# Rotated queries moved between partitions by transfers, one rotary score product for both halves, and two sets of row numbers in the expert stage

## What was changed

In the score stage:
- VectorE's cos and sin products and GpSimd's sum and difference stay as they are, but GpSimd writes them to a buffer of its own, and four transfers per pair of tensors (64 partitions x 512 numbers each) lay them out again, so that the 64 rows of each of two heads lie across the 128 partitions. `krz` and `qr` become single tensors, and the rotary score products of a tile are 2 x 4 of 256 columns.
- Rotary keys are transposed once per tile and not twice.
- The query latents go raw through transposes and products; their RMS factor multiplies the scores in the instruction that adds the mask. Only the key-value part is scaled on the latents.
- The order changes: the query transposes and the score products of the previous group stand between the latent products, the key-value transposes come after ten heads, and the spacing of rotary queries among the heads becomes 2, 4, 4, 6 in place of 4, 4, 4, 4. ScalarE, VectorE and the transfer queue follow.

In the expert stage the row numbers of gathers and adds have two buffers each; the numbers of the next turn and its first gather are issued before the targets of this one, and the copies wait for the transfers of two turns before.

```diff
--- before.py
+++ after.py
@@ -692,10 +693,11 @@
     kprod = [sb(f"ls_kprod{i}", [P, TG, RH], F32) for i in range(4)]
     cqT = [sb(f"ls_cqT{i}", [P, QC, GW], F32R) for i in range(2)]
     nkvT = sb("ls_nkvT", [P, GW], F32)
-    krz = [sb(f"ls_krz{i}", [P, HJ, GW], F32) for i in range(2)]
-    qr = [sb(f"ls_qr{i}", [P, NH // HJ, GW], F32) for i in range(2)]
+    krep = sb("ls_krep", [P, TG, 2, HALVES, RH], F32)
+    krz = sb("ls_krz", [P, HALVES, GW], F32)
     rot = [sb(f"ls_rot{i}", [P, GW], F32) for i in range(4)]
-    krep = [r[:, :].rearrange("p (t j r) -> p t j r", t=TG, j=HJ) for r in rot[0:2]]
+    turned = [[sb(f"ls_turned{i}{half}", [P, GW], F32) for half in range(2)] for i in range(2)]
+    qr = sb("ls_qr", [P, NH // HALVES, GW], F32)
     qa = sb("ls_qa", [P, NH, GW], F32)
     sc = sb("ls_sc", [P, 2, NH, S], F32)
     ex = sb("ls_ex", [P, 2, NH, S], F32)
@@ -718,19 +720,20 @@
 
 
     wdq_st, wdk_st = qa[:, :, 0:QR], qa[:, :, QR:QR + KVR]
-    wrope_st = qr[0][:, :, :].rearrange("p a b -> p (a b)").rearrange("p (c n) -> p c n", c=QC)
-    wc_st = qr[1][:, :, 0:CW]
+    wrope_st = qr[:, 0:HC, :].rearrange("p a b -> p (a b)").rearrange("p (c n) -> p c n", c=QC)
+    wc_st = qr[:, HC:2 * HC, 0:CW]
 
     ring = [pb(f"ls_ring{i}", [P, H], F32) for i in range(4)]
     s_ps = [pb(f"ls_s{i}", [P, H], F32) for i in range(2)]
     spare = [pb(f"ls_spare{i}", [P, H], F32) for i in range(2)]
     qa_ps = [ring[3], ring[0], spare[0], spare[1]]
-    kr_ps = [ring[3], spare[0]]
+    kr_ps = spare[0]
+    kv_ps = s_ps[0]
     fold_ps = [spare[0], spare[1], s_ps[0], s_ps[1]]
 
     names = """const_in wc_in wdq_in wrope_in nkv_out probs_out0 probs_out1 zeroed wc_hi wc_lo wrope_hi wrope_lo
         wabs_mm wabs_hi wabs_lo moments stats xn xT_mm xT_hi xT_lo c_mm c_sq c_raw c_ready cq_T nkv_T kr_T cq_hi cq_lo
-        nkv_sb kr_sb rope_mm rope_prod rope_sb qa_mm qa_sb s_mm s_out s_masked s_max s_sub s_exp s_sum s_rec s_prob pT p_hi p_lo
+        nkv_sb kr_sb rope_mm rope_prod rope_sb q_moved0 q_moved1 qa_mm qa_sb s_mm s_out s_masked s_max s_sub s_exp s_sum s_rec s_prob pT p_hi p_lo
         ln_step rms_step key_step settled""".split()
     s = {n: sem("ls_" + n) for n in names}
     s["x_in"] = carried["x1_in"]
@@ -762,13 +765,36 @@
                 sp.wait_ge(s["c_ready"], g + 1)
                 sp.dma_start(group_of(nkv_v, g), craw[:, :, QR:QR + KVR]).then_inc(s["nkv_out"], 16)
 
-            def probs(g):
-                for t in range(TG):
-                    n = g * TG + t
-                    sp.wait_ge(s["p_lo"], n + 2)
-                    for part, dram in zip(parts, probs_dram):
-                        dst = dram[n] if isinstance(n, int) else dram[bass.ds(n, 1)].rearrange("a p n -> p (a n)")
-                        sp.dma_start(dst, part[:, t % 2, :].bitcast(F32)).then_inc(s[f"probs_out{t % 2}"], 16)
+            def probs(g, t):
+                n = g * TG + t
+                sp.wait_ge(s["p_lo"], n + 2)
+                for part, dram in zip(parts, probs_dram):
+                    dst = dram[n] if isinstance(n, int) else dram[bass.ds(n, 1)].rearrange("a p n -> p (a n)")
+                    sp.dma_start(dst, part[:, t % 2, :].bitcast(F32)).then_inc(s[f"probs_out{t % 2}"], 16)
+
+            def move(g, i):
+
+                sp.wait_ge(s["rope_sb"], g * 4 + i + 1)
+                for half in range(2):
+                    for pair in range(2):
+                        sp.dma_start(qr[half * 64:half * 64 + 64, 2 * i + pair, :],
+                                     turned[i % 2][half][pair * 64:pair * 64 + 64, :]).then_inc(s[f"q_moved{i % 2}"], 16)
+
+            def body(g, back, ahead):
+                if ahead:
+                    loads(g + 1)
+                if back:
+                    probs(g - 1, 0)
+                move(g, 0)
+                if back:
+                    probs(g - 1, 1)
+                    probs(g - 1, 2)
+                move(g, 1)
+                if back:
+                    probs(g - 1, 3)
+                stores(g)
+                move(g, 2)
+                move(g, 3)
 
             sp.dma_start(const[:, :], d["const"][:, 0:C_COUNT]).then_inc(s["const_in"], 16)
             sp.dma_start(qscale[:, :], d["q_scale"]).then_inc(s["const_in"], 16)
@@ -777,34 +803,33 @@
             sp.dma_start(wdk_st, d["ls_WdkT"]).then_inc(s["wdq_in"], 16)
             sp.dma_start(wc_st, d["ls_Wc"]).then_inc(s["wc_in"], 16)
             sp.dma_start(wrope_st, d["ls_Wrope"]).then_inc(s["wrope_in"], 16)
-            loads(1)
-            stores(0)
+            body(0, False, True)
             with sp.Fori(1, G - 1) as g:
-                loads(g + 1)
-                stores(g)
-                probs(g - 1)
-            stores(G - 1)
-            probs(G - 2)
+                body(g, True, True)
+            body(G - 1, True, False)
 
             sp.wait_ge(s["xT_mm"], G * TG)
             sp.dma_start(value_weights(front), d["lv_WdvT"]).then_inc(carried["wdv_in"], 16)
             sp.wait_ge(s["xn"], G * TG)
             sp.dma_start(front[0][:, :, :], d["lv_Wo"][:, 0:TG, :]).then_inc(carried["wo_in0"], 16)
-            probs(G - 1)
+            for t in range(TG):
+                probs(G - 1, t)
             sp.wait_ge(s["nkv_out"], G * 16)
             for i in range(2):
                 sp.wait_ge(s[f"probs_out{i}"], (NT // 2 + 1) * 32)
 
         @block.gpsimd
         def _(pool):
-            for i in range(2):
-                nc.gpsimd.memset(krz[i][:, :, :], 0.0).then_inc(s["zeroed"], 1)
+            nc.gpsimd.memset(krz[:, :, :], 0.0).then_inc(s["zeroed"], 1)
 
             def rotate(g, i):
 
                 pool.wait_ge(s["rope_prod"], g * 4 + i + 1)
-                nc.gpsimd.tensor_tensor(qr[0][:, i, :], rot[0][:, :], rot[1][:, :], ALU.subtract)
-                nc.gpsimd.tensor_tensor(qr[1][:, i, :], rot[2][:, :], rot[3][:, :], ALU.add).then_inc(s["rope_sb"], 1)
+
+                if not (first(g) and i < 2):
+                    pool.wait_ge(s[f"q_moved{i % 2}"], (g * 2 + i // 2) * 64)
+                nc.gpsimd.tensor_tensor(turned[i % 2][0][:, :], rot[0][:, :], rot[1][:, :], ALU.subtract)
+                nc.gpsimd.tensor_tensor(turned[i % 2][1][:, :], rot[2][:, :], rot[3][:, :], ALU.add).then_inc(s["rope_sb"], 1)
 
             def subtract(g, t):
                 pool.wait_ge(s["s_max"], g * TG + t + 1)
@@ -885,6 +910,39 @@
                     nc.scalar.activation(wrope[0][:, c, :], wrope_st[:, c, :], ACT.Copy,
                                          scale=qscale[:, c:c + 1]).then_inc(s["wrope_hi"], 1)
 
+            def latent_copy(g, t):
+                act.wait_ge(s["c_mm"], g * TG + t + 1)
+                if t == 0 and not first(g):
+
+                    act.wait_ge(s["nkv_T"], g)
+                    act.wait_ge(s["nkv_out"], g * 16)
+                nc.scalar.copy(craw[:, t, :], ring[t][:, 0:CW]).then_inc(s["c_raw"], 1)
+
+            def latent_squares(g, t):
+                act.wait_ge(s["c_raw"], g * TG + t + 1)
+                for n, (a, z) in enumerate(((0, QR), (QR, QR + KVR))):
+
+                    if not (first(g) and t == 0 and n == 0):
+                        act.wait_ge(s["c_sq"], (g * TG + t) * 2 + n)
+                    nc.scalar.activation(squares[:, 0:z - a], craw[:, t, a:z], ACT.Square,
+                                         accum_out=sumsq[:, n, t:t + 1]).then_inc(s["c_sq"], 1)
+
+            def query_high(g, n):
+                act.wait_ge(s["cq_T"], g * 2 + n + 1)
+                tok = slice(n * 2 * P, (n + 1) * 2 * P)
+                nc.scalar.copy(cqT[0][:, :, tok],
+                               ring[n][:, :].rearrange("p (t c q) -> p c t q", t=2, c=QC)).then_inc(s["cq_hi"], 1)
+
+            def rope_keys(g):
+                if first(g):
+                    act.wait_ge(s["zeroed"], 1)
+                act.wait_ge(s["kr_T"], g + 1)
+                for j in range(HALVES):
+                    for half in range(2):
+                        rows = slice(half * 64 + j * RH, half * 64 + (j + 1) * RH)
+                        last = nc.scalar.copy(krz[rows, j, :], kr_ps[rows, :])
+                last.then_inc(s["kr_sb"], 1)
+
             def body(g, back, ahead):
                 for t in range(TG):
                     act.wait_ge(s["xT_mm"], g * TG + t + 1)
@@ -892,51 +950,35 @@
                                    ring[t][:, :].rearrange("p (c q) -> p c q", c=HC)).then_inc(s["xT_hi"], 1)
                 if first(g):
                     weights_high()
+                latent_copy(g, 0)
                 if back:
                     exponent(g - 1, 0)
-                for t in range(TG):
-                    act.wait_ge(s["c_mm"], g * TG + t + 1)
-                    if t == 0 and not first(g):
-
-                        act.wait_ge(s["kr_T"], g * 2)
-                        act.wait_ge(s["nkv_out"], g * 16)
-                    for n, (a, z) in enumerate(((0, QR), (QR, QR + KVR))):
-
```

(281 more changed lines are left out.)

3 lines of the change are left out of this document (2 added, 1 removed).

## What the kernel has to compute

```python
# second layer, on the normalised x (S = 32 here: each sequence attends to itself)
norm_q = rmsnorm(x @ W_cq, q_scale)                     # 256 wide
q_nope = (norm_q @ W_dq_nope).reshape(B, S, NH, 128)    # NH = 16 heads
q_rope = (norm_q @ W_dq_rope).reshape(B, S, NH, 64)
norm_kv = rmsnorm(x @ W_ckv, kv_scale)                  # 128 wide
k_nope = (norm_kv @ W_dk_nope).reshape(B, S, NH, 128)
k_rope = (x @ W_krope).reshape(B, S, 1, 64)
q_rope = apply_rope_single(q_rope, cos, sin)            # x1*c - x2*s, x1*s + x2*c
k_rope = apply_rope_single(k_rope, cos, sin) / NH
scores = jnp.einsum('bhqd,bhkd->bhqk', concat(q_nope, q_rope), concat(k_nope, k_rope)) * scale
attn = softmax(where(causal, scores, -1e9))

# third layer, after an rmsnorm
topv, topi = jax.lax.top_k(softmax(h @ router_w), 2)    # weights divided by their sum
moe = sum over the two experts of topv * (silu(h @ w_gate[e]) * (h @ w_up[e])) @ w_down[e]
```

## Where the time went without the edit

| what | value |
|---|---|
| time, median of 3 runs | 2080.14 us (2078.71 to 2081.51) |
| time of the profiled execution, and its span | 2078.36 us, 2076.5 us |
| busy over the span: PE, PEld, DVE, ACT, POOL | 87%, 67%, 51%, 40%, 24% |
| score stage, 450 to 886 us: PE, DVE, ACT, POOL busy; granted clock | 416.8, 300.3, 207.4, 140.6 us; 1.00 |
| expert stage, 1632 to 2076 us: PE, DVE, ACT, POOL busy; granted clock | 386.2, 110.2, 118.9, 188.9 us; 0.97 |
| rotary product on VectorE, L1066, 128x512 | 676 ns each, 128 of them |
| rotation's sum on GpSimd, L806, 128x512 | 1376 ns each |
| store of a 256 KB tile of probabilities, issue to landing | 2.1 us median |
| matmul steps of a head's or rotary query product (L113 to L115) | 0.227 us apart, 6 per head, 12 per pair of rotary products |

### Profiler output for the unedited kernel

One profiled execution on the slowest core, in us unless ns is written; L12 is line 12 of the kernel. 1 busy time (PEld: TensorE's weight loads), 2 busy tenths in 40 slices (PEclk: granted clock), 3 DMA queues, 4 the chain that ended last, 5 costly groups with the idle time before them and its releaser, 6 DMA issues. The chain is left out here.

```text
span 2076.5 us, 33633 instructions
## 1 busy us (share of the span) xinstructions
PE 1810.3 (87%) x11572; PEld 1390.1 (67%) x11573; DVE 1055.8 (51%) x2197; ACT 823.9 (40%) x1471; POOL 500.3 (24%) x432
## 2 busy tenths in 40 slices
PE   5999998599999999959999999999842798899885
PEld 4777775587777778727777777877632565566653
DVE  6776774447776666764444345344349422222221
ACT  5776674445545545342332232232134132222221
POOL 4222321023332233310000000000015244444443
PEclk9999999899999999979999999999976899999998
DMA  3221231401111111263343344144042244544443
GB/s 127 76 82 66 78 114 56 133 22 66 45 56 56 45 66 40 87 202 82 87 113 97 77 117 117 38 117 118 21 181 118 56 87 85 90 85 88 91 86 61
DMA packets 95422, 178.08 MB, mean 86 GB/s; under 512 B 8976, under 2 KB 28176, under 8 KB 92944
## 3 DMA queue, kind: packets, MB, share of 16 engines
q1 hardware_dynamic: 79248, 139.73, 21.0%
q0 software_dynamic: 16128, 37.76, 10.0%
HBM read 114.02 MB, written 63.44 MB: 85 GB/s over the span
## 5 line engine op out<-in xcount | busy, mean ns | idle before, releaser
L1588 DVE TENSOR_TENSOR lv_oT<-lv_pv,lv_oT 128x512 fp32r<-128x512 f32 x128 | 88.1, 690 | 267.3 <-ACT lv_oT L1478 264.5
L1478 ACT CAST lv_oT<-lv_pv 128x512 fp32r<-128x512 f32 x128 | 75.2, 588 | 355.2 <-PE lv_pv L1740 355.2
L113 PE MATMUL lv_out<-lv_wvo,lv_oT 128*128 128x512 f32 x512 | 205.7, 402 | 9.2 <-DVE lv_x L1598 8.6
L115 PE MATMUL lv_out<-lv_wvo,lv_oT 128*128 128x512 f32 x512 | 204.0, 399 | 0.0
L114 PE MATMUL lv_out<-lv_wvo,lv_oT 128*128 128x512 f32 x512 | 203.3, 397 | 0.0
L1440 POOL COPY front<-lv_x 128x512 f32<-128x512 f32 x32 | 18.6, 617 | 579.6 <-DMA out<-front 499.0
L1949 POOL DMA_INDIRECT out<-ex_y,ex_to_row x72 | 114.4, 1589 | 165.2 <-DMA out<-ex_y,ex_to_row 123.4
L2227 PE MATMUL ex_y_ps<-ex_wd,ex_aT 128*128 x288 | 141.0, 613 | 9.0 <-issue 8.4
L2153 DVE TENSOR_TENSOR ex_gated<-ex_gu_ps,ex_gated 128x256 f32<-128x256 f32 x72 | 30.6, 425 | 203.9 <-ACT ex_gated L2010 203.9
L113 PE MATMUL ex_gu_ps<-ex_wgu,ex_hT 128*128 x288 | 120.7, 419 | 3.5 <-DVE ex_hT L2148 2.1
L113 PEld LDWEIGHTS lv_out<-lv_wvo,lv_oT 128*128 128x128 f32 x512 | 97.9, 191 | 36.2 <-issue 15.2
(11 more groups left out here) (322 smaller groups left out, 4564.0 us busy)
## 6 DMA issues: line engine op xcount, KB each, us to landing
lv_probs<-probs SPq DMA_DIRECT2D x96, 256.0 KB, 3.9
probs<-ls_parts SPq DMA_DIRECT2D x64, 256.0 KB, 2.1
front<-in_x SPq DMA_DIRECT2D x8, 1024.0 KB, 5.2
xa_xres<-in_x SPq DMA_DIRECT2D x8, 1024.0 KB, 5.1
front<-x SPq DMA_DIRECT2D x8, 1024.0 KB, 5.7
lv_xres<-x SPq DMA_DIRECT2D x8, 1024.0 KB, 7.9
h<-front SPq DMA_DIRECT2D x8, 1024.0 KB, 4.3
ex_wgu<-in_ex_Wgu SPq DMA_DIRECT2D x8, 1024.0 KB, 14.9
```

What stands on the lines that cost most here:

```text
L113: nc.tensor.matmul(out, a[0], b[0], start=first, stop=False)
L115: return nc.tensor.matmul(out, a[1], b[0], start=False, stop=last)
L1478: nc.scalar.copy(oT[0][:, t % 2, :, b * S:(b + 1) * S], pv_ps[b % 2][:, :].rearrange("p (h q) -> p h q", h=NH)).then_inc(s["o_hi"], 1)
L1588: nc.vector.tensor_tensor(oT[1][part], pv_ps[b % 2][:, :].rearrange("p (h q) -> p h q", h=NH), oT[0][part].bitcast(F32), ALU.subtract).the ...
```

## Expected

TensorE was taken to pace the score stage and the chain of scatter-adds the expert stage. From 2080 us, 33 us net in the score stage and 27 us in the expert stage came off, giving 2020 us, range 1998 to 2044.

## On the chip

The kernel now needs 1.9% less time.

The changed kernel takes 2041.4 us (median of 4 runs, 2038.7 to 2043.6) against 2079.4 us before on the same chip: ratio 0.9814, 95% interval [0.9802, 0.9826], so 38 us less (36 to 41). The profiled execution has a span of 2041.8 us.

What follows compares the result with a forecast made beforehand.

Steps and rivals of the forecast that it cites:

- The expert chain: Expert stage: a second buffer takes row copy and gather out of the scatter-add chain, ideal 29 us, taken as 27.
- Half the columns: Score stage: rotary products pass half the columns, 0.88 us less a tile, 28 us over 32 tiles.
- The waits on the key rotation and the score transposes: Score stage: the new order lets TensorE work through these waits of 8.7 and 7.8 us, some 16 us gained.
- 2 us a group come back as waits: Score stage: new waits at the rotary queries and last rotation take back 14 to 16 us in all.
- The late last rotation: Score stage: VectorE 2.7, GpSimd 2.75, transfers about 2.5 us, behind the statistics, against some 10 us of TensorE work.
- The rotary queries: Score stage: two heads, 2.7 us, between first and second rotary queries, called less than VectorE's four products of 0.68 us.
- The strongest way to slower: Score stage: late moved queries cost eight groups 12 us each, 96 against 77 us gained, 2099 us; chance of slower 0.02.

## Review

### Why the prediction was right in direction and range, and its gain too large by 22 us

The forecast was 2020 us, 60 us less than before, 33 us of it in the score stage and 27 in the expert stage, within 1998 to 2044; measured were 2041.4 us, 38 us less. The main cause of the gain is the chain of scatter-adds in the expert stage, from which the copy of row numbers and a gather were taken out once a turn: with that part of the change alone the kernel took 2053.96 us, 24.9 us less than before. The main cause of the shortfall is the group boundary of the score stage, where the rotated queries now arrive by transfer about 2.3 us too late, seven times, and TensorE's clock falls at four of these places: with the next group's statistics moved ahead of that place the kernel took 2018.44 us, and with the transfers left out 2019.00 us.

Point by point:

- *The expert chain: 27 us expected of an ideal 29.* Right, and 2 us too large. Of the 17 steps between turns 16 had stood at 7.19 us on the mean (6.99 to 7.46), and the last, without a gather, at 5.75 us already; the steps inside a turn were 5.58 us on the mean, and not the 5.43 us of the one that was read, and after the change a step across a turn is about 5.6 us too. 16 x 1.6 us is 26 us, and the adds stand over 397.5 us in place of 422.1, 24.6 us less. TensorE stayed under the chain, as said: it was busy 388.4 of the 421 us from 1620 to 2041 us, and its waits for gathered rows fell from 27.3 to 1.1 us.
- *Half the columns: 0.88 us a tile, 28 us.* Right: a tile's rotary part went from 1.75 to 0.86 us in front of another score tile, and from 1.87 to 0.97 us in front of a product of another kind. With eight products on zeros a tile, which put as many columns back, the kernel took 19 us more (13 to 26), not 28: longer score products hide 5.8 us of the waits for VectorE's rotary products (12.2 us after the change, 6.4 us with the zeros), and the clock cost 1.7 us less in that run.
- *The waits on the key rotation and the score transposes, 16 us, go.* Right: neither is left in the changed kernel, nor the 1.6 us on the query latents.
- *2 us a group come back as waits, 14 to 16 us in all.* This is the step that failed, in its size. The two kinds of place were named rightly, the rotary queries behind too little work and the late last rotation, but they cost 12.2 and 16.4 us of waits, 28.6 in all, 4 us a group.
- *The late last rotation, within that step.* The forecast had set some 10 us of TensorE work against a chain of 2.7 + 2.75 + 2.5 us "behind the statistics" without adding the statistics in. At the boundary near 680 us the last rotary query product was through at about 672 us, and TensorE had 10.3 us of work from there, to 682.2 us. But VectorE was in the next group's moments and statistics until 675 us; with 2.5 us on VectorE, 2.6 on GpSimd, three issues of 0.6 us ahead of the last transfer and 2.4 us for that one the queries were there at about 684.7 us, 12.7 us after the product. The transfers were taken for one of 2.5 us; they are 1.8 us of issues ahead of the last and then its own 2.4 us from issue to landing. The Trainium skill, in "DMA: Bandwidth & Descriptors", under "Anatomy of one DMA", gives a fixed cost of about 2.0 us and then the bytes at 436 GB/s, for the transfers of GpSimd; for 128 KB that would be an estimate of 2.3 us, and the 2.4 us measured here for transfers of SyncE lie near it. Its rule under "Rules for kernel authors", to issue a transfer early and wait for it late, is what moving the statistics did.
- *The rotary queries, within that step.* The forecast called the 2.7 us of two heads less than VectorE's four products of 0.68 us; these are 2.7 us as well, so that comparison alone gives no wait. The trace shows what does: near 650 us the first rotary queries were through TensorE at 646.8 us, VectorE was still on the scores of the group before and took them up at 648.78 us, and TensorE waited 1.12 us. The second such wait, at the fourth rotary queries, is 0.63 us in that group, behind the key-value part's RMS norm on VectorE. No run moved that work, so this part is read from the trace alone.
- *The clock.* Not in the forecast at all. TensorE idled 2.3 us on the mean at each boundary, and at four of the seven the granted clock fell to half speed (1.2 of 2.4 GHz); 16 score products that take 1.05 us took 1.57. That is 6.8 us of lost work in a stage that had run at 1.00 throughout. With the wait gone, the clock stayed at 1.00. The Trainium skill, in "TensorE: Matmul & The Clock Gate", under "HAM oscillation — how this bites in real kernels", describes a kernel in which TensorE waits for a transfer and the next products start at half clock; the traces show the same here, behind waits that are shorter than those of that kernel. By its Part 1 the monitor behind the clock is free-running, so that the same wait need not always have the same effect. The traces fit that and do not prove it: of six waits of 2.46 to 2.54 us four were followed by half clock and two were not, and with the products on zeros added the same waits were followed by it at three boundaries, among them the first, where the changed kernel had kept its clock.
- *The strongest way to slower, transfers so late that each group waits 12 us.* The mechanism came true at 2.3 us a group. Wait and clock together took 23 us of the gain, not more than all of it.

The score stage from the first to the last score product nearly adds up: 436.4 us before; 28 us of columns, 4 us of key transposes and 18 us of old waits less; 16.4 + 12.2 us of new waits and 6.8 us of clock more; that gives 421.8 us, and 425.8 were measured. The cause of the 4 us between them stays open in the main. One part of them is that TensorE now goes over from a score tile to a product of another kind four times a group and not twice, and the first step of that product takes 0.34 us (643.96 to 644.30) in place of 0.23. With 5.5 us gained ahead of the first score product, by the new order in the first group, and 2.1 us lost between the last one and the next stage, 14.0 us are handed on.

### What to carry to other kernels

When an operand takes a new way to its consumer (here through transfers between partitions), write its chain out link by link from the trace, with the issue of each transfer in series and the landing behind the last, and set it against the work that the consumer has left; then look at what stands in the producer's queue ahead of the first link. Here 5.5 us of statistics in a queue with room elsewhere decided over 23 us. And in a loop that carries a dependent chain of transfers, a second buffer for the small operands (row numbers) is worth the copy and the issue that stood between two links, here 1.6 us a turn, as long as the engine beside the chain has room; TensorE had. When the length of a group of products is compared, compare it in front of the same neighbour.

### What the runs showed of the hardware that was not expected

- A wait of TensorE of at most 2.5 us, in a stage in which it is otherwise nearly always busy, was followed by half clock at four of seven boundaries and not at the three others. Of the three, two had waits as long (2.52 us at 503.47 us and 2.54 us at 684.77 us, against 2.46 us at 623.74 us, one of the four), the last had 1.43 us. In 436 us of the stage before the change, with waits of at most 1.2 us, it never fell.
- A transfer of 64 partitions x 2 KB inside SBUF took SyncE 0.60 us to issue and 2.4 us from issue to landing; leaving all 128 of them out (2019.00 us) gave no more than making the last ones early (2018.44 us).
- Float32 score products on 32-column weights take time by their columns: 32 of 128 columns took 1.75 us, 16 of 256 columns, as many columns, 1.73 us (882.39 to 884.12 us, with the products on zeros), and 8 of 256 columns 0.86 us. In front of a product with 128-column weights each of these was 0.11 us longer (1.87, 1.84 and 0.97 us).
